# A deformable convolution's plan made by half images, with fewer steps of stage one ahead of the convolution

## The diff under test

The plan is made for half an image, after the steps `m` with `j` of 4 and 8, with the same 19 operations on half the tiles. Steps 0 to 10 of stage one stand ahead of slot 0, whatever image they belong to; the rest runs beside the slots. The constants are split in three groups with a semaphore each; blocks 0 and 1 are loaded ahead of most constants, and a step loads the block three steps ahead (before: one). TensorE waits for the identity first, and for the weights of the offsets only ahead of their first use.

```diff
-AHEAD, PARTS = 3, 4
-BLOCKS_AT = PARTS * ((BATCH - 1) * A_STEPS - AHEAD + VERT + 2)
+LOADED, AHEAD, PARTS = 5, 3, 4
+A_FIRST, A_END = 5 + A_LAST, BATCH * A_STEPS + A_LAST
+BLOCKS_AT = PARTS * (BATCH * A_STEPS + VERT - A_FIRST)
...
-def a_steps_before():
-
-    return [(i, 0, A_STEPS) for i in range(A_STEPS + A_LAST)] + [(i, A_STEPS, BATCH * A_STEPS) for i in range(A_STEPS, A_STEPS + AHEAD)]
...
     i, part = divmod(slot, PARTS)
-    i += A_STEPS + AHEAD
-    return (i, part) if slot >= 0 and i < BATCH * A_STEPS + A_LAST else (None, part)
+    return (i + A_FIRST, part) if slot >= 0 and i + A_FIRST < A_END else (None, part)
+
+
+def half_image(m):
+
+    b, j = divmod(m, A_STEPS)
+    return 2 * b + j // BT - 1 if 0 <= b < BATCH and j in (BT, 2 * BT) else None
...
         @block.sync
...
+            def load_block(m):
+
+                if m < BATCH * A_STEPS and (n := a_block(m)) is not None:
+                    r = n % XR
+                    at(sp, a_tab[r], 64 * (n // XR))
+                    if n == XR - 1:
+                        sp.wait_ge(s_border, 16 * 4 * BATCH)
+                    at(sp, a_tr, 2 * (n - XR + 1))
+                    sp.dma_start(xb[r], x_blocks[n]).then_inc(a_x[r], 16)
+
+            load_block(0)
+            sp.dma_start(ident[:], ident_c).then_inc(s_ident, 16)
+            load_block(1)
...
+                sp.dma_start(dst, src).then_inc(s_first, 16)
+            for m in range(2, LOADED):
+                load_block(m)
...
-            def put_plan(bi):
-
-                sp.wait_ge(a_math, MATH * (bi + 1))
-                for jj in range(BLOCKS):
-                    sp.dma_start(plans[BLOCKS * bi + jj], plan[:, jj * 2 * PLAN:(jj + 1) * 2 * PLAN]).then_inc(plan_out, 16)
-
-            def stage_one(i, lo, hi, first_load=0):
+            def put_plan(hb):
+
+                sp.wait_ge(a_math, MATH * (hb + 1))
+                for s in range(BT * hb, BT * (hb + 1)):
+                    sp.dma_start(plans[s], plan[:, s % BLOCKS * 2 * PLAN:(s % BLOCKS + 1) * 2 * PLAN]).then_inc(plan_out, 16)
+
+            def stage_one(i):
...
-                for m in (0, 1) if i == 0 else (i + 1,):
-                    if first_load <= m and (n := a_block(m)) is not None:
...
+                if i + AHEAD >= LOADED:
+                    load_block(i + AHEAD)
...
-            before = a_steps_before()
-            for i, lo, hi in before[:A_STEPS + A_LAST]:
-                if i <= A_STEPS + AHEAD - 1:
-                    stage_one(i, lo, hi)
+            for i in range(A_FIRST):
+                stage_one(i)
             put_plan(0)
-            sp.wait_ge(plan_out, 16 * BLOCKS)
+            sp.wait_ge(plan_out, 16 * BT)
             load_plan(0, 0)
             load_plan(0, 1)
-            for i, lo, hi in before[A_STEPS + A_LAST:]:
-                stage_one(i, lo, hi, A_STEPS + AHEAD + 1)
...
-                    if part == 2 and i % A_STEPS == A_LAST - 1 and i > 2 * A_STEPS:
-                        put_plan(i // A_STEPS - 1)
+                    if part == 2 and (hb := half_image(i - A_LAST)):
+                        put_plan(hb)
...
         @block.scalar
...
-                    if lo <= m < hi and m % A_STEPS == A_STEPS - 1:
+                    if (hb := half_image(m)) is not None:
+                        msk = off[:, TILES // 2 * (hb % 2):TILES // 2 * (hb % 2 + 1), 18:27]
                         act.wait_ge(a_offev, m + 1)
-                        act.activation(msk, off[:, :, 18:27], ACT.Sigmoid).then_inc(a_sig, 1)
+                        act.activation(msk, msk, ACT.Sigmoid).then_inc(a_sig, 1)
...
         @block.vector
...
-            dve.wait_ge(s_const, 16 * 16)
...
-            def image_math(bi, part):
+            def half_math(hb, m, part):
...
+                first, many = TILES // 2 * (hb % 2), TILES // 2
+                g, msk, t1, gf = (a[:, first:first + many] for a in (off[:, :, 0:18], off[:, :, 18:27], t1_all, gf_all))
+                plan_v = plan_all[:, first // 2:(first + many) // 2]
...
         @block.tensor
...
-            pe.wait_ge(s_const, 16 * 16)
+            pe.wait_ge(s_ident, 16)
...
+                    if m == 0:
+                        pe.wait_ge(s_first, 16 * 8)
...
-            for i, lo, hi in a_steps_before():
+            for i in range(A_FIRST):
                 for part in range(PARTS):
-                    stage_one(i, part, lo, hi)
+                    stage_one(i, part)
```

More of the change, by code:

```diff
@@ L220, in metaformer_kernel @@
         plan = yg[:].rearrange("p n k c -> p (n k c)")[:, 0:BLOCKS * 2 * PLAN]
-        plan_v = plan.rearrange("p (h q u) -> p h q u", q=CORNERS + 1, u=HU)
+        plan_all = plan.rearrange("p (h q u) -> p h q u", q=CORNERS + 1, u=HU)
         flat, at_word[0] = wcur[:].rearrange("p n h w -> p (n h w)"), 0
@@ L228, in metaformer_kernel @@
         off = place_in(TILES * NOFF).rearrange("p (t o) -> p t o", o=NOFF)
-        g, msk = off[:, :, 0:18], off[:, :, 18:27]
-        t1 = place_in(TILES * 18).rearrange("p (t o) -> p t o", o=18)
-        gf = place_in(TILES * 18).rearrange("p (t o) -> p t o", o=18)
+        t1_all = place_in(TILES * 18).rearrange("p (t o) -> p t o", o=18)
+        gf_all = place_in(TILES * 18).rearrange("p (t o) -> p t o", o=18)
         flat, at_word[0] = tile_buf[:], 0
@@ L242, in metaformer_kernel @@
         psum = ctx.enter_context(nc.psum_tensor("psum", [P, 8, 512], fp32))
-        s_const, s_wc, s_blocks = sem("s_const"), sem("s_wc"), sem("s_blocks")
+        s_ident, s_first, s_const, s_wc, s_blocks = (sem(n) for n in ("s_ident", "s_first", "s_const", "s_wc", "s_blocks"))
         plan_out, plan_in = sem("plan_out"), [sem(f"plan_in{h}") for h in range(2)]
@@ L285, in _ @@
         def _(sp):
[L286 to L289, removed]
-                sp.dma_start(dst, src).then_inc(s_const, 16)
@@ new lines, in _ @@
+            load_block(0)
+            sp.dma_start(ident[:], ident_c).then_inc(s_ident, 16)
+            load_block(1)
+            for dst, src in ((woff_sb.rearrange("p k d m -> p (k d m)"), woff), (shift.rearrange("p d m -> p (d m)"), shift_c),
+                             (offb, offbias.partition_broadcast(P)), (grid, grid_c), (above, above_c), (stage_bias, bias_rows), (low[:], low_c),
+                             (stage_pick, pick_c)):
+                sp.dma_start(dst, src).then_inc(s_first, 16)
@@ new lines, in _ @@
+            for m in range(2, LOADED):
+                load_block(m)
+            for dst, src in ((rw[:].rearrange("p k e -> p (k e)"), rwt), (ones[:], ones_c), (upper[:], upper_c), (iota8[:], iota_c),
+                             (tri8[:].rearrange("p a b -> p (a b)"), tri_c), (thr[:], thr_c), (jidx[:], jidx_c)):
+                sp.dma_start(dst, src).then_inc(s_const, 16)
+            def put_plan(hb):
+                sp.wait_ge(a_math, MATH * (hb + 1))
+                for s in range(BT * hb, BT * (hb + 1)):
+                    sp.dma_start(plans[s], plan[:, s % BLOCKS * 2 * PLAN:(s % BLOCKS + 1) * 2 * PLAN]).then_inc(plan_out, 16)
@@ L300, in stage_one @@
+            def stage_one(i):
                 m = i - TABLE
-                if lo <= m < hi and (n := a_block(m)) is not None:
+                if 0 <= m < BATCH * A_STEPS and (n := a_block(m)) is not None:
                     bb, jj, r = n // BLOCKS, n % BLOCKS, n % XR
@@ L308, in stage_one @@
                             sp.dma_start(dst, xb[r][half * W:(half + 1) * W, :, :]).then_inc(a_tab[r], 16)
-                for m in (0, 1) if i == 0 else (i + 1,):
-                    if first_load <= m and (n := a_block(m)) is not None:
[L311 to L317, removed]
+                if i + AHEAD >= LOADED:
+                    load_block(i + AHEAD)
+                if i == 4:
                     sp.dma_start(wc_sb[:], wc).then_inc(s_wc, 16)
@@ L353, in _ @@
                     if part == 0:
-                        stage_one(i, A_STEPS, BATCH * A_STEPS, A_STEPS + AHEAD + 1)
-                        for j in (2 * (i - A_STEPS - AHEAD), 2 * (i - A_STEPS - AHEAD) + 1):
+                        stage_one(i)
+                        for j in (2 * (i - A_FIRST), 2 * (i - A_FIRST) + 1):
                             fill(j)
-                    if part == 2 and i % A_STEPS == A_LAST - 1 and i > 2 * A_STEPS:
-                        put_plan(i // A_STEPS - 1)
+                    if part == 2 and (hb := half_image(i - A_LAST)):
+                        put_plan(hb)
                 if slot == BLOCKS_AT:
@@ L367, in _ @@
                         sp.wait_ge(stt, 6 * slot)
-                        if (s + 1) % BLOCKS == 0 and h == 0:
-                            sp.wait_ge(plan_out, 16 * (s + 1 + BLOCKS))
+                        if (s + 1) % BT == 0 and h == 0:
+                            sp.wait_ge(plan_out, 16 * (s + 1 + BT))
                         load_plan(s + 1, h)
@@ L400, in _, with block_root @@
             pool.wait_ge(s_half, 1)
-            def block_root(i, lo, hi):
```

(71 more changed lines are left out.)

## What the kernel has to compute

```python
x = x + conv(layernorm_c(x))          # x: (4, 64, 64, 256) float32
t = tokens(x); t = t + moe(layernorm(t))

def conv(x):                          # deformable 3x3 convolution, 256 -> 256 channels
    off  = conv3x3(x, offset_kernel) + offset_bias     # 27 numbers per pixel
    mask = sigmoid(off[..., 18:])
    gyx  = clip(base + patch + off[..., :18], 0, 65)   # nine sampling points per pixel
    w, ys, xs = bilinear weights and corners of gyx    # four corners per point
    bil  = sum over corners of w * pad(x)[b, ys, xs] * mask
    return bil.reshape(..., 9 * 256) @ kernel + bias

def moe(t):                           # 8 experts, the best 2 of each token, 256 -> 256 -> 256
    return t + sum over its two experts of weight * (gelu(t @ w1 + b1) @ w2 + b2)
```

## Baseline

| | before |
|---|---|
| time, median of 3 (lowest to highest) | 2722.18 us (2716.98 to 2722.87) |
| the profiled execution's own time | 2722.45 us |
| its span in the trace | 2720.6 us |
| TensorE matmul busy | 2373.4 us (87%) |
| VectorE busy | 1886.6 us (69%) |
| GpSimd busy | 1868.5 us (69%) |
| ScalarE busy | 1565.0 us (58%) |
| moved by DMA | 867.48 MB, mean 319 GB/s |

### Its profile

How to read it: one execution, slowest core, us unless ns; L and a number is a source line. 1 busy time by engine, 2 the same in 40 slices (tenths; PEclk the granted TensorE clock), 3 DMA queues, 4 the chain that set the end, 5 groups by cost and what they waited for, 6 DMA issues and landing times. The chain is left out here.

```text
span 2720.6 us, 48441 instructions
## 1 busy us (share of the span) xinstructions
PE 2373.4 (87%) x14600; PEld 2117.6 (78%) x14600; DVE 1886.6 (69%) x5391; ACT 1565.0 (58%) x3763; POOL 1868.5 (69%) x1735
## 2 busy tenths in 40 slices
PE   6599999967998898989988998999988998899592
PEld 6589898956987787778877887888777877798482
DVE  2377979867876688768786778777866876675112
ACT  3355545533765576557665665666655664577383
POOL 1256656677767777777777777777777777774534
PEclk9799999988999999999999999999999999999896
DMA  7599999998989999999999999999999998996364
GB/s 225 170 401 394 389 396 380 318 338 296 349 304 328 341 363 333 320 334 363 338 335 327 369 339 335 334 364 339 344 329 331 358 340 298 317 365 206 129 184 130
DMA packets 367757, 867.48 MB, mean 319 GB/s; under 512 B 49032, under 2 KB 177288, under 8 KB 367248
## 3 DMA queue, kind: packets, MB, share of 16 engines
q0 software_dynamic: 190464, 671.20, 68.4%
q1 hardware_dynamic: 175776, 191.60, 20.8%
q10 hardware_dynamic: 1264, 1.59, 0.2%
HBM read 723.38 MB, written 140.85 MB: 318 GB/s over the span
## 5 line engine op out<-in xcount | busy, mean ns | idle before, releaser
L803 DVE SCALAR_TENSOR_TENSOR arena<-arena,plan_st 128x256 f32<-128x256 f32 x3456 | 1412.3, 478 | 435.0 <-ACT arena L519 431.9
L426 POOL DMA_INDIRECT arena<-corner_table,plan_st x1152 | 1261.5, 1095 | 459.4 <-issue 260.3
L874 PE MATMUL psum<-wc_sb,bt 128*128 128x256 f32 x4608 | 1140.8, 392 | 163.1 <-ACT bt L524 162.4
L874 PEld LDWEIGHTS psum<-wc_sb,bt 128*128 128x128 f32 x4608 | 859.6, 195 | 296.5 <-ACT bt L524 193.4
L519 ACT ACTIVATE arena<-arena,plan_st 128x256 f32<-128x256 f32 x1152 | 560.7, 506 | 654.8 <-DMA arena<-corner_table,plan_st 646.6
L958 PE MATMUL psum<-ident,arena 128*128 128x128 f32 x2304 | 354.8, 277 | 33.4 <-DVE arena L803 33.0
L958 PEld LDWEIGHTS psum<-ident,arena 128*128 128x128 f32 x2304 | 293.1, 144 | 103.5 <-DVE arena L803 45.2
L457 POOL DMA_INDIRECT yg<-ysort,pos x256 | 258.8, 1011 | 149.4 <-issue 71.5
L443 POOL DMA_INDIRECT usort<-arena,pos x256 | 275.2, 1075 | 109.5 <-issue 77.8
L524 ACT ACTIVATE bt<-psum 128x512 f32<-128x512 f32 x576 | 334.4, 581 | 18.8 <-PE psum L958 17.8
L918 PE MATMUL psum<-experts,tile_buf 128*128 x1280 | 322.6, 379 | 0.0
(11 more groups left out here) (102 smaller groups left out, 1418.9 us busy)
## 6 DMA issues: line engine op xcount, KB each, us to landing
xin<-usort SPq DMA_DIRECT2D x160, 256.0 KB, 6.5
ysort<-tile_buf SPq DMA_DIRECT2D x160, 256.0 KB
arena<-in_x SPq DMA_DIRECT2D x64, 512.0 KB, 10.5
corner_table<-arena SPq DMA_DIRECT2D x128, 256.0 KB, 6.9
arena<-corner_table,plan_st POOLq DMA_INDIRECT x1152, 7.1
out<-acc SPq DMA_DIRECT2D x128, 128.0 KB, 4.8
usort<-xin SPq DMA_DIRECT2D x40, 256.0 KB
experts<-in_wblk SPq DMA_DIRECT2D x1, 4108.0 KB, 16.5
```

The costliest lines, as they stand in the source:

```text
L426: pool.indirect_dma_start(ring[r], None, tables[s // BLOCKS], bass.IndirectOffsetOnAxis(ap=plan_st[:, v // HU, CORNERS, v % HU:v % HU + 1] ...
L803: dve.scalar_tensor_tensor(out=dst, in0=ring[(2 * slot + t) % RING][:, q * C:(q + 1) * C], scalar=plan_st[:, v // HU, q, v % HU:v % HU + 1 ...
L874: ins = pe.matmul(psum[:, h, t * C:(t + 1) * C], bt[:, q % 2, n:n + P], wc_sb[:, w:w + C], start=False, stop=k9 == TAPS - 1 and k == KC - ...
```

## Expected

It took the opening before the first gather as pure waiting, and the slots as bound by full DMA and busy TensorE. 23 us won, 4 and 2 us given back, sum -17 us: 2705 us, range 2690 to 2717.

## Measured

Faster: a run takes 1.5% less time than it did.

| | before | after |
|---|---|---|
| time, median of 4 (lowest to highest) | 2721.18 us (2716.98 to 2722.87) | 2679.38 us (2674.32 to 2680.36) |
| the profiled execution's own time | 2722.45 us | 2674.32 us |
| first gather starts | 117.77 us | 85.92 us |
| 220th gather (slot 110) issued, about | 567 us | 527 us |

The ratio is 0.9845, 95% interval 0.9828 to 0.9862: 42 us faster.

A forecast was written before the change was run, and what follows sets the result against it.

The forecast's parts named there:

- The start of the opening: Start of the opening: block 0 loaded first, ScalarE normalises at 12.4 us instead of 19.82, 7.4 us won.
- The math of the first half done near 80 us: End of the opening: the first half's math needs only steps 0 to 4, estimated done near 80 us.
- What follows the math: End of the opening: SyncE finishes step 10, plan's stores near 87 us, first gather near 95: 23 us won.
- The work given back beside the slots: Beside the slots: one more step of stage one and the plan's math in seven halves cost 4 + 2 us.
- The slower side: Beside the slots: small math links and table switches stall each half some 6 us, about 2741 us; chance 0.08.

## Review

### Why the prediction was wrong, step by step

The kernel became 42 us faster, 2679.38 us (in a second measurement 38 us), where 17 us were forecast, with 2690 us as the lower end of the range. The cause of the gain: the first gather starts 31.9 us earlier, at 85.92 instead of 117.77 us, and everything behind it moves along. Beside the slots another 8.2 us are won up to the 220th gather, 9.0 up to the 260th, where stage one is through in both kernels. So the difference to the forecast is 9 us ahead of the first gather, and beside the slots 9 us won where 6 were to be paid, 24 of 25 us. In what follows, the lead is by how much earlier a kernel issues the same gather than the kernel before.

- **The start of the opening: right.** The prediction had ScalarE held to 12.4 us by its own border stores and table load, and 7.4 us won. ScalarE began at 13.27 instead of 19.82 us, TensorE at 15.49 instead of 22.04: 6.5 us, so a little less.
- **The math of the first half done near 80 us: right.** It ended at 80.06 us. The prediction gave no working for this figure, so the hit shows little.
- **What follows the math: wrong, by 9 us.** The prediction let SyncE finish a table block ahead of the plan's stores, which put them at 87 us and the first gather at 95. But the table stores run two steps behind the load of their block, and step 10, the last ahead of the plan, has none: its turn falls on the step of an image that has no block. The trace has the plan's stores at 80.09, directly behind the math, and the next table stores at 84.31, behind the reading of the plan. The first gather came at 85.92 us. Of the 9 us, 7 are this turn of SyncE and 2 the way from the plan's stores to the first gather, 5.83 us where 7 to 8 were forecast.
- **The work given back beside the slots: wrong, nothing of the 6 us shows.** The prediction took a DMA share of 1.03 and a busy TensorE to mean that each piece of work moved there is paid for, 4 us for one more step of stage one and 2 us for the plan's smaller operations. With the half plan and its short opening alone (constants ahead of the blocks, loads one step ahead) the lead was 18.5 us at the first gather, 20.4 at the 220th and 22.5 at the 260th, and the kernel took 2700.52 us, 18 to 30 us less than the kernel before: on balance no cost shows. VectorE did 16.5 us more work between the first and the 220th gather, in time in which it had been idle (busy 380.9 of 448 us, before 364.5 of 451). A busy share says that an engine has work, not that one step more lengthens the slots by its length. That moved work is free is not shown, though. With four steps and a half plan more ahead of the slots the first gather moved to 120.1 us, 34 us behind the changed kernel; 4 us of that had come back by the 260th gather, and by the times (2703.76 us) 11 to 15 us.
- **The loads three steps ahead: left out of the sum beside the slots.** There VectorE stood 10.5 us for blocks before the change, 9.50 of them at once, since SyncE was held for 12.49 us by the issue of four table stores ahead of the load. After it, no such wait is left. With the loads put back to one step ahead and all else kept, VectorE waited 18.3 us for blocks, the lead grew by 2.9 us up to the 220th gather instead of 8.2 (by 4.9 instead of 9.0 up to the 260th), and the kernel took 2694.09 us. So in the changed kernel the early loads are worth some 4 to 5 us beside the slots; with the constants ahead of the blocks they were worth some 3.5 us up to the 220th and less than 1 us up to the 260th. The rest of the gain there is unexplained: the half plan alone gains 4.0 us up to the 260th gather, with 22.1 us of waits for blocks. The Trainium skill says in "Trainium Kernel Development and Optimization", Key Constraints, that DMAs issued from different engines run on the same 16 DMA engines and interleave. The trace fits this: the issue of four such stores took 2.63 to 4.59 us in the opening before the change, and up to 12.49 us beside the gathers of GpSimd.
- **The slower side** was put down to the small math links and table switches stalling each half by some 6 us. Seven halves lie beside the slots, and behind the last of them the lead was 9.0 us larger than at the first gather.

How the 31.9 us of the opening divide: 18.5 us belong to the half plan with its eleven steps, by the kernel that has only those. The other 13.4 us belong to the order of the loads. In that kernel, blocks ahead of the constants alone bring 10.9 us, loads three steps ahead alone 6.2 us; they overlap. Alone on the kernel before, both kinds of early loads took the first gather from 117.8 to 111.8 us and the time to 2715.03 us, 1 to 11 us under the kernel before.

What stays open: what one step beside the slots costs while DMA is full, as the half plan alone shows no cost and four steps fewer a return; where beside the slots the rest of the gain comes from; and how much of the early loads' gain the new waits of GpSimd for later plans take back (16.0 us in the changed kernel, 9.3 in its second profile, 28.8 with the early loads alone, none before). None of these was tried by itself.

### What to carry to other kernels

Cut the chain ahead of the first unit of the main loop: only what that unit needs has to come first, and here the whole program moved with the first gather. Before a queue's turn is put on the path, count in the program which step's work is really issued there. The price of work moved beside a loop is measured, by how far the loop has come at a fixed count, not read from busy shares; the count has to lie behind all of the moved work, as the lead swung by more than 10 us on the way and was steady only after the last plan. A wait of an in-order engine is weighed in the same way: putting 18.3 us of waits for blocks back cost some 4 to 5 us of lead, while the lead won by taking away a wait of 9.50 us was used up four slots later by other work.

### What was not expected of the hardware

The issue of four table stores of 256 KB took 2.63 to 4.59 us of SyncE's time in the opening of the kernel before. Beside the slots, at a DMA share of 1.0, most of the 24 issues took 2.6 to 5.9 us, but one 9.32 and one 12.49 us, so that a load behind them was late. In the changed kernel six of 24 took 7.5 to 13.5 us; there the loads were early enough that VectorE did not wait for them. And executions of one kernel on one chip scattered by more than the parts in question: 2711.77 to 2727.85 us for the kernel before, 2707.14 to 2721.24 us with the early loads alone. In the first profile of the changed kernel the last gather had a lead of 48.4 us, in the second 39.1, with the same 40.1 us at the 220th.
